# A fused two-layer kernel: the last loop written out, its order and buffers changed, and half of the weighted columns made on GpSimd

## What was changed

- All loops over the chunks are written out, on every engine.
- `numbers` and `cells` leave the totals and stand at the end of the chunk before, behind `find` 3 (`all_cells`).
- `xh` and `root` move to `ev`, `gx` and `ga` to `sm`; ScalarE's wait for `h_ok` goes.
- TensorE: gates ahead of logits and skip projection; `turn` ahead of the hidden tiles.
- ScalarE: the first three tiles and `weights` follow the sigmoids; exponential, square and root follow tile 10.
- VectorE: `logits`, `indices`, `columns`, the gate product, `rows` and `weighted` come ahead of the recurrence.
- `weighted` on VectorE makes the first 128 tokens of 256. GpSimd makes the second 128, in four products, behind its hidden products, and TensorE's scatter waits for them ahead of block 8 (`late_ok`).

```
-        xh, gx, ga, root = (hid[:, LRU_TILE + k] for k in range(4))
+        xh = root = ev[:].rearrange("r a b c s -> r (a b c s)")
+        gx, ga = (sm[:, 2 * k:2 * k + 2].rearrange("r a b c s -> r (a b c s)") for k in range(2))
@@ GpSimd @@
+                def weighted(n):
+                    pool.wait_ge(hot_ok, n + 1)
+                    for t0 in range(P, PAIRS * P, WPIECE):
+                        span = slice(t0, t0 + WPIECE)
+                        for part in range(WPARTS):
+                            out = cw[:, span, part].rearrange("p t (c x) -> p t c x", x=2)
+                            one = cone[:, span].rearrange("p t (c x) -> p t c x", x=2)
+                            w = wp[:, part, span, None, :].to_broadcast([P, WPIECE, CC, 2])
+                            last = nc.gpsimd.tensor_tensor(out, one, w, ALU.mult)
+                    last.then_inc(late_ok, 1)
+
-                with pool.Fori(0, STEPS - 1) as j:
+                weighted(0)
+                for j in range(STEPS):
                     products(j)
                     hidden(j)
-                products(STEPS - 1)
-                hidden(STEPS - 1)
+                    if j + 1 < STEPS:
+                        weighted(j + 1)
@@ ScalarE, hidden @@
-                        if i == LRU_TILE:
-                            act.wait_ge(h_ok, j + 1)
@@ ScalarE, chunk @@
-                    act.wait_ge(gate_ok, 2 * j + 2)
+                    hidden(j, 0, EARLY)
+                    if n is not None:
+                        weights(n)
+                    hidden(j, EARLY, TILES)
+                    act.wait_ge(lg_ok, j + 1)
+                    nc.scalar.activation(w8[:, :, 0:XE], w8[:, :, 0:XE], ACT.Exp).then_inc(exp_ok, 1)
+                    act.wait_ge(gx_ok, j + 1)
                     nc.scalar.activation(root, ga, ACT.Square, scale=a_col[:, 0:1]).then_inc(sq_ok, 1)
                     act.wait_ge(sq_ok, j + 1)
                     nc.scalar.activation(root, root, ACT.Sqrt, scale=-1.0, bias=1.0).then_inc(root_ok, 1)
-                    hidden(j, 0, EARLY)
-                    act.wait_ge(lg_ok, j + 1)
-                    nc.scalar.activation(w8[:, :, 0:XE], w8[:, :, 0:XE], ACT.Exp).then_inc(exp_ok, 1)
-                    if n is not None:
-                        weights(n)
-                    hidden(j, EARLY, HT)
+                    hidden(j, TILES, HT)
@@ VectorE @@
+                def all_cells(n):
+                    link, after = links(n, step_ok, PER, [0])
+                    numbers(n, link)
+                    for x in range(len(CELL_BLOCKS)):
+                        cells(x, link, after)
...
-                def totals_and_cells(j, n, made):
+                def totals_and_best(j, n, made):
                     link, after = links(n, step_ok, PER, made)
                     for k in range(SB):
                         total(j, k)
-                        if k == 1:
-                            numbers(n, link)
-                        elif 2 <= k < 2 + len(CELL_BLOCKS):
-                            cells(k - 2, link, after)
-                        elif 2 + len(CELL_BLOCKS) <= k < 2 + len(CELL_BLOCKS) + TG:
-                            best(k - 2 - len(CELL_BLOCKS), link, after)
+                        if 2 <= k < 2 + TG:
+                            best(k - 2, link, after)
@@ VectorE, weighted @@
-                    for t0 in range(0, PAIRS * P, WPIECE):
+                    for t0 in range(0, P, WPIECE):
@@ VectorE, chunk @@
                         select(n, made)
+                    logits(j, link, after)
+                    if n is not None:
+                        indices(n, made)
+                        columns(n, made)
+                    gated(j)
+                    if n is not None:
+                        rows(0, PAIRS * P)
+                        weighted(n, made)
                     recur(j, link, after)
-                    if n is not None:
-                        one_hots(n, made)
                     gate(j, link, after)
...
                         find(n2, 3)
+                        all_cells(n2)
@@ TensorE, scatter @@
+                        if k == BANKS:
+                            pe.wait_ge(late_ok, j + 1)
@@ TensorE, chunk @@
-                    for g in range(TG):
-                        last = nc.tensor.matmul(sim[1][:, g * XE:(g + 1) * XE], x2T[:, g * P:(g + 1) * P], gwT[:], start=True, stop=True)
-                    last.then_inc(lg_mm, 1)
                     if n is not None:
                         dense(n, GI + 1, GI + 2)
-                    for g in range(TG):
-                        blk, out = slice(g * P, (g + 1) * P), sim[0][:, g * D:(g + 1) * D]
-                        nc.tensor.matmul(out, x2T[:, blk], wdx[:], start=(g == 0), stop=False, skip_group_check=True)
-                        nc.tensor.matmul(out, pe_T[:, blk], wdx2[:], start=False, stop=False, skip_group_check=True)
                     pe.wait_ge(xh_ok, j + 1)
                     for k, bank in enumerate((hps[1][:], yps[:].rearrange("p n d -> p (n d)"))):
                         nc.tensor.matmul(bank, wg[:, k], xh, start=True, stop=True).then_inc(gate_mm, 1)
                     if n is not None:
                         dense(n, GI + 2, CC)
+                    for g in range(TG):
+                        last = nc.tensor.matmul(sim[1][:, g * XE:(g + 1) * XE], x2T[:, g * P:(g + 1) * P], gwT[:], start=True, stop=True)
+                    last.then_inc(lg_mm, 1)
+                    for g in range(TG):
+                        blk, out = slice(g * P, (g + 1) * P), sim[0][:, g * D:(g + 1) * D]
+                        nc.tensor.matmul(out, x2T[:, blk], wdx[:], start=(g == 0), stop=False, skip_group_check=True)
+                        nc.tensor.matmul(out, pe_T[:, blk], wdx2[:], start=False, stop=False, skip_group_check=True)
+                    if n is not None:
                         pe.wait_ge(g_ok, CC * n + CC)
+                        turn(n)
                     pe.wait_ge(gate_ok, 2 * j + 2)
                     hidden(j, 0, EARLY)
-                    if n is not None:
-                        turn(n)
                     hidden(j, EARLY, TILES)
```

More of the change, by code:

```diff
@@ L746 @@
 EARLY = 3
-LRU_TILE = TILES - 4
 RPIECE = 16
@@ L751 @@
 LINKS = 19
+NUMBER_LINKS = 2
 def memory_and_second_layer(nc, io, t, m):
@@ L891, in store @@
                     sp.wait_ge(out_ok, 16 * (j + 1))
-                with sp.Fori(0, STEPS - 1) as j:
+                for j in range(STEPS):
                     store(j)
-                    load(j + 1)
-                store(STEPS - 1)
+                    if j + 1 < STEPS:
+                        load(j + 1)
             @block.gpsimd
@@ L1023, in _ @@
                 normed(1)
[L1024 to L1027, removed]
+                for j in range(STEPS):
+                    chunk(j, j + 1 if j + 1 < STEPS else None, j + 2 if j + 2 < STEPS else None)
             @block.vector
@@ L1177, in one_hots, with halves, one_hot @@
                     link(nc.vector.tensor_scalar(cb, ci[:, :, None].to_broadcast(twice), off[:], None, ALU.add))
+                    after()
+                def halves(x, cols):
+                    return x.rearrange("p t (c x) -> p t c x", x=2), cols // 2
+                def one_hot(dst, cols, idx, t0, t1):
+                    out, half = halves(dst[:, t0:t1], cols)
+                    return nc.vector.tensor_tensor(out, idx[:, t0:t1, None, :].to_broadcast([P, t1 - t0, half, 2]),
+                                                   iota_r[:, 0:cols].rearrange("p (c x) -> p c x", x=2)[:, None].to_broadcast([P, t1 - t0, half, 2]),
+                                                   ALU.is_equal)
@@ new lines, in columns, with rows, weighted @@
+                def columns(n, made):
+                    link, after = links(n, step_ok, PER, made)
+                    for t0 in range(0, PAIRS * P, P):
+                        last = one_hot(cone, 2 * CC, cb, t0, t0 + P)
+                    link(last)
+                def rows(first, last):
+                    for t0 in range(first, last, RPIECE):
+                        one_hot(rone[:], RR, rb, t0, t0 + RPIECE)
+                def weighted(n, made):
+                    link, after = links(n, step_ok, PER, made)
@@ L1178, in one_hots @@
                     dve.wait_ge(hi_ok, 2 * n + 2)
-                    link(nc.vector.tensor_tensor(wp[:, 1], wr[:, :, None].to_broadcast(twice), wp[:, 0], ALU.subtract))
+                    link(nc.vector.tensor_tensor(wp[:, 1], wr[:, :, None].to_broadcast([P, PAIRS * P, 2]), wp[:, 0], ALU.subtract))
                     after()
[L1182 to L1190, removed]
@@ L1191, in one_hots @@
-                    link(last)
-                    after()
-                    for t0 in range(0, PAIRS * P, WPIECE):
+                    for t0 in range(0, P, WPIECE):
                         span = slice(t0, t0 + WPIECE)
@@ L1223, in normed, with logits @@
```

(20 more changed lines are left out.)

15 lines of the change are left out of this document (10 added, 5 removed).

## The program it belongs to

```
# memory layer: 8 heads, 32 x 32 keys, the best 8 of each half, the best 8 of their pair sums
scores -> top 8 per half -> 8 x 8 sums (20 can win) -> top 8 -> softmax -> weights w, expert index e
out[token] += sum over (head, k) of w * gelu(x . key_in[e]) * key_out[e]
# second layer: normalise, gated linear recurrence, then 4 used experts
gx, ga = sigmoid(xh @ W_gx + b), sigmoid(xh @ W_ga + b)
h[t] = (a * ga[t]) * h[t-1] + sqrt(1 - (a * ga[t])^2) * gx[t] * xh[t]
x = x + mixer(h);  x = x + sum over 2 of 4 experts of gate * (silu(x w1) * (x w3)) w2
```

## Where the time went without the edit

| | |
|---|---|
| runs | 1117.61, 1114.64, 1114.09 us, median 1114.64 |
| profiled execution | 1111.18 us, span 1109.3 us |
| granted clock of TensorE, mean | 0.892 |
| TensorE busy | 859.1 us (77%) |
| VectorE busy | 842.7 us (76%) |
| ScalarE busy | 626.9 us (57%) |
| GpSimd busy | 500.7 us (45%) |

### Profiler output for the unedited kernel

The page is one execution under the profiler, slowest core; times in us unless marked ns, Lnnn a source line. Parts: engine busy times, 40 slices in busy tenths (PEclk is TensorE's granted clock), DMA queues, the critical chain, the costliest instruction groups (busy, mean ns, idle before and its releaser), DMA issues.

```text
span 1109.3 us, 14539 instructions
## 1 busy us (share of the span) xinstructions
PE 859.1 (77%) x4736; PEld 501.7 (45%) x4736; DVE 842.7 (76%) x2216; ACT 626.9 (57%) x1119; POOL 500.7 (45%) x298
## 2 busy tenths in 40 slices
PE   2777639889889889883431588997799888997998
PEld 2323324444444444463210453666355653675465
DVE  5676468999999999935789986997699986942201
ACT  4366779999999999942130237232644137332532
POOL 0022207998999999930000214524165215542333
PEclk9888858999999999997565598997999898998799
DMA  2133242252253241103400000000000000000000
GB/s 84 40 122 110 79 132 77 58 133 77 57 133 95 58 117 55 38 1 130 174 1 0 2 1 1 1 1 21 0 0 0 21 1 0 1 22 1 0 1 10
DMA packets 21998, 51.49 MB, mean 46 GB/s; under 512 B 3902, under 2 KB 10977, under 8 KB 21545
## 3 DMA queue, kind: packets, MB, share of 16 engines
q1 hardware_dynamic: 21929, 50.66, 15.5%
HBM read 39.90 MB, written 10.75 MB: 46 GB/s over the span
## 4 chain that ended last, share of the span: by engine, by line
issue 25%; PE 16%; POOL 9%; ACT 2%; DVE 1%; POOLq 0%; DVEq 0%; ACTq 0%
POOL hid L911 5%; PE hps L1428 4%; PE sps L1428 3%; POOL gg L919 3%; PE sim L1447 2%; PE yps L1447 2%; PE yps L1419 1%; PE yps L1445 1%; PE sim L1445 1%; PE sps L1410 0%; PE sim L1477 0%; PE sim L1476 0%; PE sps L1388 0%; DVE sm L1123 0%; PE hps L1480 0%
## 5 line engine op out<-in xcount | busy, mean ns | idle before, releaser
L625 POOL TENSOR_TENSOR hc<-hst,cb 128x1024 f32<-128x1024 f32 x128 | 300.0, 2373 | 52.2 <-DVE hst L587 50.8
L587 DVE TENSOR_TENSOR_SCAN hst<-dA,dbx 128x1024 f32<-128x1024 f32 x128 | 286.0, 2271 | 9.3 <-issue 5.7
L911 POOL TENSOR_TENSOR hid<-hid,h 128x512 f32<-128x512 f32 x88 | 135.9, 1554 | 218.5 <-ACT h L970 218.4
L558 ACT ACTIVATE prod<-uT,BT 128x256 f32<-128x256 f32 x442 | 188.4, 494 | 4.4 <-PE dbx L507 3.9
L507 PEld LDWEIGHTS dbx<-ident,prod 128*128 128x128 f32 x1024 | 112.7, 143 | 147.8 <-DVE hst L587 90.6
L507 PE MATMUL dbx<-ident,prod 128*128 128x128 f32 x1024 | 142.3, 283 | 41.1 <-DVE hst L587 27.1
L569 ACT ACTIVATE dA<-dtr,Au 128x1024 f32<-128x1024 f32 x128 | 145.4, 1136 | 1.5 <-DVE hst L587 1.4
L531 PE MATMUL yps<-hc,red 128*64 128x512 f32 x512 | 137.9, 618 | 3.4 <-POOL hc L625 3.4
L919 POOL TENSOR_TENSOR gg<-sm,gg 128x256 f32<-128x256 f32 x64 | 46.5, 736 | 173.0 <-DVE sm L1123 172.5
L1428 PE MATMUL hps<-x2T,w 128*128 128x512 f32 x176 | 89.7, 634 | 12.3 <-ACT hid L995 10.7
L1188 DVE TENSOR_TENSOR rone<-ecell,iota_r 128x2048 f16<-128x2048 f16 x64 | 98.7, 1614 | 0.0
(11 more groups left out here) (241 smaller groups left out, 1401.2 us busy)
## 6 DMA issues: line engine op xcount, KB each, us to landing
cb<-scr_c SPq DMA_DIRECT2D x64, 256.0 KB, 4.0
dtr<-scr_dt SPq DMA_DIRECT2D x32, 256.0 KB, 5.6
scr_xc<-xc SPq DMA_DIRECT2D x8, 512.0 KB, 3.6
scr_dt<-dt_t SPq DMA_DIRECT2D x8, 512.0 KB, 4.6
xch<-scr_xc SPq DMA_DIRECT2D x8, 512.0 KB, 4.9
w<-w_dram SPq DMA_DIRECT2D x1, 2816.0 KB
w<-w_dram SPq DMA_DIRECT2D x1, 1408.0 KB
scr_x<-x SPq DMA_DIRECT2D x2, 512.0 KB, 3.2
```

The source lines that it names most:

```text
L558: ins = nc.scalar.activation(out, u_, ACT.Copy, scale=b_)
L587: nc.vector.tensor_tensor_scan(hst[:, k % NH], dA[:, k % NA], dbx[k % 2][:], 0.0, ALU.mult, ALU.add).then_inc(scan_ok, 1)
L625: nc.gpsimd.tensor_tensor(hc[:, k % NHC], hst[:, k % NH], cb[:, g % NC_], ALU.mult).then_inc(hc_ok, 1)
L911: nc.gpsimd.tensor_tensor(h, h, h3[:, i % 2], ALU.mult).then_inc(hid_ok, 1)
```

## Forecast, written ahead of the run

In chunk 0 waits cost time up to 677.67, then VectorE bounds, TensorE close. Savings of 29.2 us took the profiled 1111.18 to 1082.0; adding 3.46 for the median gave 1085.4, say 1085, range 1076 to 1099.

## Measured

The edit saved 2.6% of the run time.

The changed kernel takes 1087.62 us (1083.79 to 1088.3, four runs) against 1114.85 in the same measurement: ratio 0.9741, interval 0.9716 to 0.9766. A second set on another chip (experiment e11, the same kernel) gave 1085.32, ratio 0.975 (0.9722 to 0.9778). The ratios are taken over the runs; the quotients of the medians are 0.976 and 0.973. The forecast was 1085, range 1076 to 1099.

The account below looks back on a forecast made before the run.

Parts of the forecast that it names:

- The sum: Savings added over chunks 0 to 3: 10.2, 9.0, 8.3 and 1.67 us, together 29.2 off the profiled 1111.18 us.
- VectorE's path: Chunk 0, VectorE from transposes (667.8) through columns, recurrence, gate and find 0: ready for find 1 at 724.0.
- The tail: Find 1 to the end of finish: 16.5 us before, 19.0 with the cells, ending at 743.4 instead of 748.32.
- TensorE's path: Chunk 0, tiles from 667.7, then 22.2, 13.7 and 19.75 us: find 1's similarities begin at 723.4, first there at 724.4.
- hidden tiles starting some 39 us behind the first total: Listed sign of being right: TensorE's hidden tiles begin about 39 us after the scatter's first total.
- 2 to 5 us later. That is all the moved columns are worth: With all eight weighted columns on VectorE, find 1 would start 2 to 5 us later.
- TensorE sets its end: Chunk 2 has no finds, so TensorE bounds it; it saves 2.9 + 2.3 + 3.1 = 8.3 us.
- The loop gap: Turn between chunks 0 and 1: 2.38 us without any wait, expected to go once loops are written out.
- The collision: Rival: cells at the chunk's end wait for late or long GpSimd weighted products; plus 11 us, 1097; chance 0.13.
- The first half did not stay slow: Rival: first half of tiles stays slow, VectorE reaching find 1 some 5 us after TensorE; 13 us, 1098; chance 0.14.
- GpSimd was not dearer: Rival: GpSimd's f16 broadcast product far dearer than f32; at 9 us an instruction 21 us net, 1136; chance 0.04.
- no new gap: Rival: written-out code brings new gaps, 2.4 us each at twelve places, taking back all 29; about 1114; chance 0.04.

Follow-up runs that it names:

- e11: The changed kernel itself measured again, with no edit, on another chip: 1085.32 us, ratio 0.975 to the kernel before.
- e3: Changed kernel with numbers and cells put back among the totals: 1087.2 us, ratio 0.9744 to the kernel before.
- e8: Changed kernel with GpSimd making the weighted columns of 192 of 256 tokens instead of 128: 1076.82 us, ratio 0.9652 to the kernel before.
- e7: Changed kernel with TensorE's logits and skip projection ahead of the gates again: 1093.96 us, ratio 0.9809 to the kernel before.
- e1: Changed kernel with all eight weighted products back on VectorE: 1103.62 us, ratio 0.991 to the kernel before.
- e4: Changed kernel with chunks 0 and 1 as a hardware loop again on every engine: 1086.11 us, ratio 0.9745 to the kernel before.
- e6: Changed kernel with one kind of GpSimd's weighted products made five times over, 12 instructions a chunk instead of 4: 1111.74 us, ratio 0.9962.
- e5: Changed kernel with 30 extra TensorE products a chunk, in the scatter and ahead of the mixing, results unread: 1081.29 us, ratio 0.9679.

## Afterwards

### Why the prediction was right, and where its steps were not

*The sum.* 29.2 us were forecast for a profiled execution; the two profiles of the changed kernel give 22.8 and 27.1 us of span, the medians 27.2 and 30.0. By chunk 10.2, 9.0, 8.3 and 1.7 were said; the profile of the result gives 9.3, 6.7, 9.4 and 0.1, that of e11 9.3, 8.5, 8.5 and 2.3. The stretch ahead of the chunks, put at nothing on balance, is 2.7 and 1.6 us longer. The total is right partly by luck, because misses of both signs met.

*VectorE's path* came out to a tenth in the sum, from the transposes to find 1 56.2 us, as forecast (667.8 to 724.0), but by luck: up to the weighted columns it took 35.4 us for 36.9, the columns 3.5 for 2.7, the recurrence 4.7 for 3.45, the rest 12.6 for 13.1. The tail took 18.9 for 19.0, the totals 13.2 for 12.8, the cells 2.5, and their move is worth nothing on balance (e3). Nine of the sixteen row one-hots wait for GpSimd, ten were said.

*TensorE's path.* Outputs 13.7 and second half 19.7 as said. The first half took 20.3 us, not 22.2: ten of GpSimd's products run in a row in 21.1 us, 2.1 each, where the alternation was counted at 2.28, which makes 1.2 us over the seven pairs of the sum. The terms of the sum add up to 22.0, not 22.2; what the other 0.5 are was not tried. So in chunk 0 it was VectorE that set find 1, by 1.6 us (it starts 2.7 us behind the similarity, in e8, where it waits for it, 1.1), where the prediction had TensorE by 0.4. That the tiles start earlier because of the order is shown (e7), with 3.0 us instead of 2.3.

*The step that failed: "hidden tiles starting some 39 us behind the first total".* They start at 40.7. The sum took off the totals and the gates and left the mixing between them at its old length; it grew by 1.6 us in four chunks of one profile and three of the other, 5 to 6.5 us in all. From the sum's own 39.4, the mixing adds 1.6 and the totals 0.4, and the gates' order takes off another 0.7. Where the mixing stays at 7.41 us, as in chunks 0 to 2 of e8, the tiles do start 38.9 to 39.2 us behind the first total. In the profile of the result the longer mixing eats chunk 3's gain: 0.1 us instead of 1.7. In e11, where chunk 3's mixing stayed at 7.41, that chunk gains 2.3.

*The worth of the moved columns was mis-sized.* "2 to 5 us later. That is all the moved columns are worth" was right for chunks 0 and 1 (3.3 and 3.6; 5.4 for chunk 1 against e11), but chunk 2 was left out because "TensorE sets its end". TensorE does so only as long as `add_up` is in time; with eight products beside GpSimd's second tiles it is not, and the chunk loses 7.3 us (e1). With the prologue's 2.4 the half is worth 16 us behind the new order, more than half of the gain. Of the order's 11 us, e7 shows what the gates' place is worth; e3 and e4 show nothing that can be told for cells and loops. The moves on ScalarE and VectorE and the new buffers were not tried one by one; for them only the waits that are gone from the rows speak.

*GpSimd's price* was 1.9 us, for an estimate of 2.35 between bounds of 1.27 and 4.7; the cover 7 us, for 4. *The loop gap* went from the profile; its 2.4 us could not be told in the time (e4).

*The rivals.* The collision did not come; e6 shows that it would have with a longer GpSimd stretch, at a price for the cells of the size given. The first half did not stay slow, and VectorE came to find 1 1.6 us behind TensorE, not 5. GpSimd was not dearer, and no new gap came with written-out code.

### What to carry to other kernels

Ask for each chunk, and not once for the loop, which engine would be late next if a piece of work stayed: half of the columns gave 1.5 us in the old order, which can't be told from none, and 16 in the new one. Where two engines exclude each other for whole instructions, put the moved work beside work that does not wait for it, as the finds here, and measure the cover by lengthening it. Look at the granted clock of a stage that TensorE bounds behind one that it fills only in part, and in more than one execution: the same kernel had four slow mixings in one profile and three in the next.

### What the runs showed of the hardware

- A GpSimd product of 128x1024 f16 with a broadcast operand takes 1.92 us, and 128x256 f32 0.73: for four times the elements 2.6 times the time (of another type).
- VectorE's cells, two inputs in SBUF, wait out GpSimd's f16 products (2.0 us instead of 0.28 to 0.42, e6); VectorE's weighted products wait out GpSimd's f32 hidden products (1.75 instead of 0.69, e1); the finds, which read PSUM, run beside the f16 products at their own length (1.65 us for sixteen, with and without).
- Thirty extra products of TensorE in a chunk cost nothing that the totals show (14.21 us against 14.20). With them no mixing stood at the low clock (0 of 12, without them in the changed order 22 of 32), and the medians are 4 to 6 us lower (e5).
